# Neighbourhood scores contracted over 128 rows of TensorE instead of 32, with the queries spread by DMA

## What was changed

A score matmul now reads all 128 partitions of the keys, with all four heads. Its queries come from a copy, `q0M`, in which one head's 32 partitions hold its queries and the other 96 hold zeros, so the product is unchanged. GpSimd clears this copy (4,096 float32 words in each partition for each image), and once an image's queries are drained from PSUM, four DMAs of 128 KB copy the heads' rows into it. The first score of each image waits for its four copies. Image 0's spread queries lie in `qS`, and the plain queries in `kS`, both of which the global attention fills later; the copy of image 1 is a tile of its own.

```diff
-        q0S = sb("q0S", [P, B, 2, TOK], F16)
+        q0M1 = sb("q0M1", [P, NH0, 2, TOK], F16)
-        OT0 = sb("OT0", [P, 2, P])
+        OT0 = OT[:, :, 0:P]
         qS = sb("qS", [P, 2, 2, B * TOK], F16)
         kS = sb("kS", [P, 2, B * TOK], F16)
+        q0S = kS[:, :, :].rearrange("p i (n t) -> p i n t", n=2)
+        q0M = [qS[:, :, :, :].rearrange("p a l (n t) -> p (a l) n t", n=2), q0M1]
@@ nat_score, TensorE
-                if u == UN0 // B:
-                    side_wait(pe, ("k", 1, 0))
-                    side_wait(pe, ("k", 1, 1))
+                if u % (UN0 // B) == 0:
+                    side_wait(pe, ("k", img, 0))
+                    side_wait(pe, ("k", img, 1))
+                    pe.wait_ge(heads_spread[img], 16 * NH0)
                 keep_busy(PS[:, u % 2, :])
-                hr = slice(32 * h, 32 * h + 32)
                 for part in range(2):
-                    mm = pe.matmul(PS[:, u % 2, 0:rows * WW], q0S[hr, img, part, t * P:(t + 1) * P],
-                                   k0S[hr, img, first * WW:(first + rows) * WW],
+                    mm = pe.matmul(PS[:, u % 2, 0:rows * WW], q0M[img][:, h, part, t * P:(t + 1) * P],
+                                   k0S[:, img, first * WW:(first + rows) * WW],
                                    start=(part == 0), stop=(part == 1))
@@ GpSimd
-            power(2)
+            for img in range(B):
+                if img:
+                    power(2)
+                link(pool.memset(q0M[img][:, :, :, :].rearrange("p h l t -> p (h l t)").bitcast(F32), 0.0))
+                pool.sem_inc(heads_cleared, 1)
@@ the queue that issues DMAs
+            for img in range(B):
+                sp.wait_ge(heads_cleared, img + 1)
+                side_wait(sp, ("q", img, 1))
+                for h in range(NH0):
+                    hr = slice(32 * h, 32 * h + 32)
+                    sp.dma_start(q0M[img][hr, h, :, :], q0S[hr, img, :, :]).then_inc(heads_spread[img], 16)
```

More of the change, by code:

```diff
@@ L280, in build @@
         low_rows_made = sem("low_rows_made")
+        heads_cleared = sem("nat_heads_cleared")
+        heads_spread = [sem(f"nat_heads_spread_{img}") for img in range(B)]
         ln_chain = sem("ln_chain")
```

## The program it belongs to

```python
qkv = (x @ qkv_w + qkv_b).reshape(B, H, W, 3, nh, hd)
q = qkv[0] * hd ** (-0.5)
kwin = key[:, :, idx_i][:, :, :, :, idx_j]       # 7 x 7 keys for each query
vwin = val[:, :, idx_i][:, :, :, :, idx_j]
attn = jnp.einsum('nhijc,nhiajbc->nhijab', q, kwin) + bias
attn = softmax(attn over the 49 keys)
out = jnp.einsum('nhijab,nhiajbc->nhijc', attn, vwin)
...
return out @ proj_w + proj_b
```

## Where the time went without the edit

| what | us |
|---|---|
| device time, median of 3 runs | 618.61 |
| lowest and highest run | 616.03, 623.86 |
| span of the profiled execution | 618.9 |
| PE busy in it | 548.8 (89%) |
| VectorE busy | 406.4 (66%) |
| ScalarE busy | 313.2 (51%) |
| GpSimd busy | 51.1 (8%) |

### Profiler output for the unedited kernel

One profiled execution on the slowest core, in us unless ns is written; L12 is line 12 of the kernel. 1 busy time (PEld: TensorE's weight loads), 2 busy tenths in 40 slices (PEclk: granted clock), 3 DMA queues, 4 the chain that ended last, 5 costly groups with the idle time before them and its releaser, 6 DMA issues.

```text
span 618.9 us, 10888 instructions
## 1 busy us (share of the span) xinstructions
PE 548.8 (89%) x4271; PEld 282.6 (46%) x4272; DVE 406.4 (66%) x740; ACT 313.2 (51%) x456; POOL 51.1 (8%) x106
## 2 busy tenths in 40 slices
PE   6999998998589999999999999999999833699962
PEld 5554654564134445444444454444444410266621
DVE  5545557467676656876887687776663457798753
ACT  2644445655036575555655556555656433465440
POOL 6030233212101000010000000000000000000000
PEclk9999999899669999999999999999999957899976
DMA  5000000000000000000000000000000000000001
GB/s 113 1 2 1 2 3 1 0 2 2 1 1 0 1 1 1 2 1 2 2 0 1 1 2 1 2 9 2 1 1 1 0 4 6 10 1 1 2 0 34
DMA packets 9513, 3.32 MB, mean 5 GB/s; under 512 B 8820, under 2 KB 9079, under 8 KB 9463
## 3 DMA queue, kind: packets, MB, share of 16 engines
q1 hardware_dynamic: 8182, 2.61, 1.9%
q10 hardware_dynamic: 1281, 0.01, 0.1%
HBM read 2.09 MB, written 0.52 MB: 4 GB/s over the span
## 4 chain that ended last, share of the span: by engine, by line
PE 79%; DVE 10%; issue 7%; ACT 2%; POOL 1%; POOLq 0%; DVEq 0%; ACTq 0%
PE PS L758 18%; PE PS L781 17%; PE PS L742 10%; PE PS L666 4%; PE PS L680 3%; PE PS L693 3%; PE PS L725 2%; PE PS L517 2%; PE PS L797 2%; PE PS L489 2%; PE PS L985 2%; PE PS L501 2%; PE PS L707 2%; DVE most L1547 2%; PE PS L563 2%
## 5 line engine op out<-in xcount | busy, mean ns | idle before, releaser
L1547 DVE TENSOR_REDUCE most<-PS 128x2 f32<-128x1024 f32 x128 | 156.6, 1224 | 76.7 <-PE PS L742 75.9
L1184 ACT ACTIVATE PT<-PS 128x1024 f32<-128x1024 f32 x128 | 131.0, 1024 | 98.7 <-PE PS L758 98.3
L758 PE MATMUL PS<-qS,aS 128*64 128x512 f16 x1024 | 133.9, 383 | 0.0
L781 PE MATMUL PS<-PT,V 128*64 128x512 f32 x512 | 130.8, 592 | 0.0
L742 PE MATMUL PS<-aS,qS 128*64 128x512 f16 x512 | 80.5, 395 | 10.6 <-DVE most L1547 10.4
L758 PEld LDWEIGHTS PS<-qS,aS 128*64 128x64 f16 x1024 | 56.7, 111 | 62.9 <-issue 28.2
L1140 ACT ACTIVATE prob<-sbias,negm 128x320 f32<-128x320 f32 (+1 forms) x64 | 34.3, 538 | 44.1 <-DVE negm L1593 43.8
L742 PEld LDWEIGHTS PS<-aS,qS 128*64 128x64 f16 x512 | 28.6, 112 | 42.0 <-DVE most L1547 18.5
L781 PEld LDWEIGHTS PS<-PT,V 128*64 128x64 f32 x512 | 36.0, 137 | 23.5 <-issue 0.9
L666 PE MATMUL PS<-ident 128*128 128x256 f16 x128 | 39.1, 306 | 7.3 <-DVE negm L1593 6.4
L1303 POOL TENSOR_TENSOR rstd<-var,minus_half 128x8 f32<-128x8 f32 (+1 forms) x9 | 13.5, 1505 | 357.8 <-DVE var L1411 357.8
(11 more groups left out here) (192 smaller groups left out, 670.5 us busy)
## 6 DMA issues: line engine op xcount, KB each, us to landing
xall<-in_x_dram SPq DMA_DIRECT2D x2, 256.0 KB, 4.4
out_dram<-x SPq DMA_DIRECT2D x4, 128.0 KB, 2.1
w<-in_L_attn_Wq_dram SPq DMA_DIRECT2D x2, 128.0 KB, 2.6
w<-in_L_attn_Wk_dram SPq DMA_DIRECT2D x2, 128.0 KB, 2.8
w<-in_L_attn_Wv_dram SPq DMA_DIRECT2D x2, 128.0 KB, 2.7
fc<-in_L_conv_fc_w_dram SPq DMA_DIRECT2D x2, 64.0 KB, 2.5
wu<-in_L_attn_Wu_dram SPq DMA_DIRECT2D x2, 64.0 KB, 2.4
w1s<-in_L_ffn_ffn_w_dram SPq DMA_DIRECT2D x2, 64.0 KB, 2.1
```

The costliest lines, as they stand in the source:

```text
L758: mm = pe.matmul(PS[h0:h0 + C, score_banks(t) + lane, :], aS[:, k0 + h0:k0 + h0 + C], qS[:, part, lane, toks], start=(part == 0), stop=(pa ...
L781: mm = pe.matmul(PS[cols, 6 + g % 2, :], V[:, img * NT + kt, cols], PT[:, g % 2, lane, kt, :], start=(kt == 0), stop=(kt == NT - 1))
L1184: act.activation(PT[:, g % 2, :, phase, :], PS[:, b0:b0 + 2, :], ACT.Exp).then_inc(c1["exped"], 1)
L1547: dve.tensor_reduce(most[:, g % 2, u // 2, u % 2, :], PS[:, 2:4, :], AX.X, ALU.max, negate=True)\
```

## A guess before measuring

TensorE, and above all its clock, was taken to bound the neighbourhood stage. 618.6 - 7 (earlier rise) - 2 (later low stretch) + 1 (copies) = 610.6, raised to 612.0 us; range 605 to 620, 8 times in 10.

## Timing with the edit

New time over old: 0.974, so faster.

The changed kernel takes 601.2 us (median of 4 runs, 600.5 to 603.55), the kernel before 619.51 us beside it: a ratio of 0.974, 95% interval 0.970 to 0.978. The profiled execution of the changed kernel has a span of 599.5 us against 618.9.

What follows compares the result with a forecast made beforehand.

Steps and rivals of the forecast that it cites:

- What bounds the stage: Neighbourhood stage: TensorE is the bound, its filler, score, transpose and value matmuls filling the chain of waits almost without a break.
- Their columns are the same, so at one clock PE pays nothing: Score matmuls, neighbourhood stage: going from 32 to 128 rows keeps the columns, so no cost on TensorE at one clock.
- The clock: Neighbourhood stage: matmuls on few rows don't raise TensorE's clock; 128-row scores would, for 7 us and 2 us less.
- an earlier rise: Scores from 30 to 46.5 us: clock up some 4 us after the first score, 16.5 us shrinking to 9.5, 7 less.
- the low stretch near 108 us: Stretch from 105 to 112 us, after a stall: becomes shorter or does not come, 1 to 3 us less.
- The delay of the first score: Before image 0's first score: four 128 KB copies after its queries are complete, 1 us later, at most 4.
- The clears on GpSimd fall where it has nothing to do: Clears of the spread queries' buffers: they fall in GpSimd's idle time; no cost was put in the sum.
- a clock that might not rise at once: Allowance in the sum: the terms gave 610.6 us, raised to 612 in case the clock rises late.

## Looking back

### Why the prediction was wrong

The change moves the score matmuls of the neighbourhood stage from 32 rows of the array to 128. The kernel went from 619.5 to 601.2 us; 612 was forecast, with 605 to 620 as the range. About half of the 18.3 us, some 9.4, is weight loads that no longer stand alone between matmuls of different size; most of the rest is TensorE's clock, which was at 2.4 GHz for more of the stage.

**What bounds the stage: right.** TensorE was taken for the bound, and the whole gain is there: with the clears, copies and waits of the change but the scores still on 32 rows the kernel took 621.7 us, against 621.0 for the kernel before beside it, which is no measurable difference.

**"Their columns are the same, so at one clock PE pays nothing": this step failed, by leaving out a gain.** It priced the score matmul and not its seams. In the kernel before, the weights of a 32-row matmul were not loaded while a 128-row one ran, nor the other way round, so in each unit (the scores of 128 queries of one head) two loads of 0.1 us stood between the matmuls. With 128 rows throughout they run under the matmul ahead, and a unit that TensorE bounds takes 0.81 us instead of 1.02 (both at 2.4 GHz). Over the stage, where some units wait for VectorE, this is 0.15 us each on average (measured over 31 units), about 9.4 us: the largest single part of the 18.3. Two runs show that it is the switch of size that costs. With the scores on 64 rows the two pauses were back in full and the kernel took 615.8 us; with the scores left on 128 rows and only the filler ahead of them (a matmul whose result nobody uses) on 32, it took 609.9 us, and the loads on both sides of that filler stood alone again. Why the load waits at such a switch, no run shows. The trace of before had the clue: at the same clock, the 0.37 us of a pair of 320 columns are 0.27 us of columns (640 / 2.4 GHz) and 0.10 us of something else, and the weight loads of the scores had idle time put down to "issue" ahead of them.

The Trainium skill ("TensorE: Matmul & The Clock Gate", Part 2) says that weight loads are pulled ahead of matmuls in flight when their row groups (strips of 32 rows of the array) don't conflict or when they go to a background buffer, and that row count doesn't matter for a load's time. The traces agree for 128 rows beside 128 (loads at 88.89 and 89.13 us under running matmuls) and for the time of a load (0.09 us on 32 rows, 0.10 on 128). The same page's Part 3 has them overlap "only when row_grp differs"; here the loads of matmuls on the same four groups overlap, and those that switch between one group and four don't, so the measurement decides.

**The clock: the direction was right, the size in part by luck.** Forecast were 7 us from an earlier rise and 2 us from the low stretch near 108 us. In the two profiled executions the pair of scores was at the fast pace at 32.2 us instead of 48.9; units 0 to 13 became 8.2 us shorter, of which about 2 are loads, so 6 clock. But the profiled execution of the kernel before rose late. In two other kernels with 32-row scores at that place (one with the copies added, one with image 1 alone on 128 rows) the fast pace came at 40.0 and 38.8 us, and units 0 to 13 took 19.8 us instead of 23.9, which leaves 2 us for the clock. In the changed kernel the clock rose 5.2 us after the first score, where 4 were estimated. The later low stretch didn't come: 3.8 us with some 0.6 of loads, so 3. A figure for the clock that needs no single execution is the kernel with 64-row scores: it has the pauses for loads in full, and took 5 us less than the kernel before (615.8 against 621.0).

Another 1.9 us came after the stage, where nothing was forecast: the global attention begins with a low stretch in both kernels (granted clock 0.50 for most of 157 to 180 us before, and for 147 to 161 us after), and it was shorter this time. The runs don't tie it to the change: from unit 63 to the end the eight profiled executions took 469.0 to 473.3 us, and the shortest is the kernel before with a burst of fillers, the longest the changed kernel with the same burst.

What the reason for the clock is, is less settled than that it moved. These are the profiled executions, one of each kernel (first the start of the first filler or pair of scores at the fast pace; the low stretches by the granted clock):

| scores on | 2.4 GHz reached, us | low stretches later in the stage, us |
|---|---|---|
| 32 rows (before) | 48.9 | 105 to 112 |
| 32 rows, with the copies | 40.0 | 105 to 111, 131 to 149 |
| 32 rows, after a burst of 20 fillers | 30.5 | 37 to 47, 133 to 140 |
| 32 rows, then 128 for image 1 | 38.8 | 52 to 86, none with 128 |
| 64 rows | 39.9 | none |
| 128 rows, one filler on 32 | 36.9 | none |
| 128 rows (changed) | 32.2 | none |
| 128 rows, after a burst | 29.5 | none |

Every kernel with 32-row scores lost the clock at least once within the stage, and none that had all its scores on 64 or 128 rows. The mean granted clock of the single runs fits this. Among the runs that the ratios compare it was under 0.941 in 9 of 24 of the kernel before, in 2 of 8 with the copies and 32-row scores, and in 8 of 10 with 32-row scores after the burst, but in none of the 10 runs with 64-row scores and in none of the 12 with 128-row scores throughout. The pauses for loads are there in full with 64 rows and in part with the 32-row filler, so the low stretches went with the 32-row scores and not with the pauses. The early rise did not go so cleanly: without a burst it was earliest (32.2 us) where there was neither. Why the clock rose or fell at any one place is not shown.

**The delay of the first score: the number was right, one reason wrong.** 1 us was forecast for the wait for the four copies, from queries complete at 19.8 us and 4.4 us for the copies; 1.0 us was measured. The copies took 4.25 us from the first issue to the last landing, about as forecast (in three other kernels with them 4.9 to 5.2 us to the first filler). "The clears on GpSimd fall where it has nothing to do" was true of GpSimd and not of VectorE: beside the clear of 3.5 us a VectorE copy of 0.60 us took 2.96, and the queries were complete only at 21.3 us, 1.1 of the 1.6 us by the clear. That the sum still came out near is luck, as what the first filler otherwise waits for, the values, had moved back as well: with the clear but without image 0's copies it started at 25.14 us, 0.5 later than before, and with both at 25.80, in an execution that was 0.4 us late ahead of either.

**The sum.** The forecast terms were together 7 + 2 - 1 = 8 us, of which 6.6 were kept for a clock that might not rise at once. Between the two profiled executions the same terms measured 6 + 3 - 1; 9.4 us of loads and 1.9 us after the stage were not in the forecast. The range's lower end, 605, left no room for a term that had not been thought of.

### What to carry to other kernels

Look at the seams between matmuls that use different numbers of rows: where a small one stands between full ones, count one weight load on each side, 0.1 us here, and see in the timeline whether the load starts before or after the end of the matmul ahead. Zero rows cost no columns, so padding a contraction to the size of its neighbours can pay, even through extra DMAs, if those fit in front of the first use. Where one engine clears a large buffer, look at what the others copy at that time, and not only at whether the clearing engine is free. And before the time of a pair is taken as given, divide its columns by the clock and ask what the rest is.

### What the runs showed of the hardware that was not expected

- A weight load overlaps the matmul ahead when both use 128 rows, and doesn't when one uses 32 or 64 rows and the other 128; a 64-row load is exposed as much as a 32-row one (54.97 and 54.91 us for the same 30 units, 50.47 with 128 rows).
- The granted clock reads 1.00 for 25 to 47 us of the kernel before, where 256 columns and 320 columns take the time of 1.2 GHz (0.64 us for a pair that later takes 0.37). Ahead of the first change of the clock, the durations have to be read and not this column.
- After a burst of 20 fillers over 128 rows, some 4.2 us, the granted clock was up in both kernels, in one profiled execution each. It was lost again after 7 us with 32-row scores, at a stop of 0.4 us (a stop of 0.61 us before it had no such effect), and was kept through the stage with 128-row ones, over stops of up to 1.7 us.
- Four copies within the on-chip memory, 512 KB in all, were through about 4.2 us after the first was issued (21.41 to 25.66 us).
- A VectorE copy of 32 by 896 float32 words took 2.94 to 2.96 us beside a GpSimd clear of 128 by 4,096 words, and ended 0.5 us after it; without the clear it took 0.60 us. Operations of VectorE that ran beside the clear for image 1 (36.2 to 39.7 us), a product of 0.69 us among them, kept their usual time.
